# Attention scores: both banks' products inside each group of turned scores

## What was changed

Beside the turned products of a group, TensorE now issues the first product of both straight banks after the first two turned products, and the second product of both after the last two. Before, only bank 0's products stood in the group, and both of bank 1 followed as a run of their own. The wait for the reading of bank 1 moves with its first product. The group's signal to ScalarE is sent at its last turned product as before.

```diff
                 p = 2 + 2 * turned_pair(j, n)
-                first = score(i, c + 1, u, 2 * (1 - q)) if beside else iter(())
+                beside = [score(i, c + 1, u, 2 * (1 - q) + e) for e in range(2)] if beside else []
                 for k in range(2):
                     for g in (2 * q, 2 * q + 1):
                         head = slice(32 * g, 32 * g + 32)
                         last = pe.matmul(ps[:, p + g % 2, k * D:(k + 1) * D], kst[slot][head, b, hg, k * P:(k + 1) * P],
                                          qst[slot][head, b, hg, :], start=True, stop=True)
-                    scored = next(first, None)
-                last.then_inc(t_full, 1)
-                if beside:
-                    scored.then_inc(s_full, 1)
-                    scores(i, c + 1, u, 1 - q, (1,))
+                    if k:
+                        last.then_inc(t_full, 1)
+                    for one in beside:
+                        scored = next(one)
+                        if k:
+                            scored.then_inc(s_full, 1)
```

## The program it belongs to

```python
q = _rope(q, d_rope)          # 8 heads, 8 values each, 256 positions
k = _rope(k, d_rope)
scores = jnp.einsum('bhqd,bhkd->bhqk', q, k) / jnp.sqrt(jnp.float32(kc))
p_attn = jax.nn.softmax(scores, axis=-1)
out = jnp.einsum('bhqk,bhkd->bhqd', p_attn, v)
```

## Where the time went without the edit

| | before |
|---|---|
| median of three runs | 286.79 us |
| the profiled execution's own time | 286.72 us |
| its span | 284.8 us |
| TensorE products (PE) busy | 223.1 us, 78% |
| VectorE (DVE) busy | 230.0 us, 81% |
| ScalarE (ACT) busy | 194.0 us, 68% |
| reductions of the straight scores, L1050 | 128, 81.8 us busy, 686 ns each |
| TensorE's granted clock, 150 to 170 us / 170 to 250 us | 0.76 / 1.00 |

### Its profile

The page is one execution under the profiler, slowest core; times in us unless marked ns, Lnnn a source line. Parts: engine busy times, 40 slices in busy tenths (PEclk is TensorE's granted clock), DMA queues, the critical chain, the costliest instruction groups (busy, mean ns, idle before and its releaser), DMA issues.

```text
span 284.8 us, 5685 instructions
## 1 busy us (share of the span) xinstructions
PE 223.1 (78%) x2053; PEld 120.3 (42%) x2058; DVE 230.0 (81%) x454; ACT 194.0 (68%) x276; POOL 103.9 (36%) x149
## 2 busy tenths in 40 slices
PE   0097437977585794685979999999999999998994
PEld 0053224442453643532442434343434343347993
DVE  3949995998699999999897698979797988636663
ACT  2539233468889889683466788878797878874552
POOL 6980993000014003655445172636454910100000
PEclk9999859999989898567595799999999999999999
DMA  6960000008302200010100101010101010000111
GB/s 210 400 230 1 0 0 2 0 1 321 121 3 55 96 2 0 10 46 0 30 24 22 36 10 49 16 48 17 42 23 43 26 37 3 1 2 2 37 55 58
DMA packets 12466, 14.80 MB, mean 52 GB/s; under 512 B 2248, under 2 KB 10520, under 8 KB 12440
## 3 DMA queue, kind: packets, MB, share of 16 engines
q1 hardware_dynamic: 12440, 14.46, 15.8%
HBM read 10.17 MB, written 1.05 MB: 39 GB/s over the span
## 4 chain that ended last, share of the span: by engine, by line
PE 43%; DVE 42%; ACT 6%; issue 4%; DMA 2%; SPq 1%; POOL 0%; DVEq 0%; ACTq 0%
DVE mx L1050 12%; PE ps L1521 8%; PE ps L1733 5%; PE ps L1503 4%; PE ps L1472 4%; DVE pp L986 3%; DVE xc L917 3%; PE ps L1320 3%; DVE hh L989 3%; PE ps L1408 2%; PE ps L1744 2%; PE ps L1449 2%; DVE am L1011 2%; DVE bb L973 1%; PE ps L1300 1%
## 5 line engine op out<-in xcount | busy, mean ns | idle before, releaser
L1050 DVE TENSOR_REDUCE mx<-ps 128x2 f16<-128x512 f32 x128 | 81.8, 686 | 15.4 <-PE ps L1472 14.6
L1472 PE MATMUL ps<-xpp 31*128 31x256 f16 x256 | 44.4, 291 | 6.3 <-DVE mx L1050 5.0
L453 POOL TENSOR_TENSOR taps<-taps,ropet 128x512 f32<-128x512 f32 x16 | 20.6, 1286 | 55.7 <-ACT taps L631 46.7
L744 ACT ACTIVATE xc<-ps 128x1024 f32<-128x1024 f32 x32 | 30.6, 1003 | 6.0 <-PE ps L1503 6.0
L1320 PE MATMUL ps<-W,xq 128*128 128x512 bf16 x91 | 24.7, 417 | 5.6 <-ACT xq L555 1.9
L1503 PE MATMUL ps<-xpp 32*128 32x256 f16 x256 | 27.4, 284 | 1.2 <-ACT xc L744 0.9
L1521 PE MATMUL ps<-xc,dtt 128*32 128x256 f32 x256 | 22.8, 421 | 0.0
L1472 PEld LDWEIGHTS ps<-xpp 31*128 31x128 f16 x256 | 12.8, 94 | 22.4 <-DVE mx L1050 21.0
L744 ACT ACTIVATE al<-ps 128x1024 f32<-128x1024 f32 x16 | 16.4, 1025 | 6.2 <-PE ps L1503 6.2
L744 ACT ACTIVATE pp<-ps 128x1024 f32<-128x1024 f32 x16 | 16.4, 1024 | 4.9 <-PE ps L1503 4.9
L1503 PEld LDWEIGHTS ps<-xpp 32*128 32x128 f16 x256 | 8.4, 93 | 22.4 <-issue 8.7
(11 more groups left out here) (173 smaller groups left out, 560.0 us busy)
## 6 DMA issues: line engine op xcount, KB each, us to landing
xpp<-xpp SPq DMA_DIRECT2D x96, 32.0 KB, 1.9
W<-w_x SPq DMA_DIRECT2D x1, 2048.0 KB, 12.1
W<-w_gate SPq DMA_DIRECT2D x1, 2048.0 KB, 7.5
X<-x_in SPq DMA_DIRECT2D x2, 512.0 KB, 4.5
W<-w_dt SPq DMA_DIRECT2D x1, 1024.0 KB, 7.5
W<-w_lin SPq DMA_DIRECT2D x1, 1024.0 KB, 10.0
X<-ctx_in SPq DMA_DIRECT2D x1, 1024.0 KB, 5.8
out<-R SPq DMA_DIRECT2D x8, 128.0 KB, 1.7
```

The costliest lines, as they stand in the source:

```text
L453: pool.tensor_tensor(tqk[:, n], tqk[:, n], ropet[:], ALU.mult).then_inc(qk_add[n], 1)
L744: act.activation(pt[2 * u + q], ps[:, p:p + 2, :], ACT.Exp).then_inc(e_ok, 1)
L1050: dve.tensor_reduce(mx[b][:, hg, :, 2 * pair + e], ps[:, e, :].rearrange("p (q k) -> p q k", q=2), AX, ALU.max, negate=True).then_inc(s_re ...
L1472: yield pe.matmul(ps[:, g % 2, q * D:(q + 1) * D], qst[slot][head, b, hg, q * P:(q + 1) * P], kst[slot][head, b, hg, :], start=True, stop= ...
```

## Expected

It took VectorE and TensorE to feed each other through two score banks: 1.2 us lost per tile, 0.2 to 0.3 returned, net about 0.9, seven tiles 6 us, taken as 5. It predicted 292.0 us, range 287.0 to 298.0.

## Measured

Run time went up by 4.8%.

The changed kernel took 300.33 us, the median of three runs (299.99 to 301.5), against 286.79 us before: a ratio of 1.0482, with a 95% interval of 1.0439 to 1.0525. The profiled execution's span is 299.6 us, against 284.8 us.

What follows compares the result with a forecast made beforehand.

Steps and rivals of the forecast that it cites:

- alternate filling is lost: Attention steps scoring a next tile: neither score bank is full when VectorE comes free, a 0.3 to 0.45 us gap per pair.
- Three bare boundaries: Within VectorE's runs of four and six reductions, one and two boundaries pay in full: 3 x 0.39 = 1.2 us per tile.
- small operations cover the gap: At most other pair boundaries VectorE has small operations, or already idles 0.53 or 0.88 us behind TensorE.
- the missing run of its own: Where VectorE already idles behind TensorE, dropping bank 1's separate run of products gives back 0.2 to 0.3 us per tile.
- the net: Loss per tile after the return: about 0.9 us, over seven tiles 6 us.
- the lower clock of the first tiles: In the first tiles the lower granted clock may hide some loss, so 5 us is taken instead of 6.
- The strongest way to the other side: TensorE sets most pairs; four products per group save 0.1 us in each of 56 pairs, ending at 281 us; faster 0.13.

## Afterwards

### Why the prediction had the direction right and the size wrong

The main cause: the new order puts the second product of bank 0 behind the wait for bank 1. VectorE reads the two banks one after the other, as a pair of reductions, so no bank is full when it finishes a pair, and where it has nothing else to do it stands for about 0.42 us. With bank 0's second product moved ahead of that wait, and all other straight products left in the group, the kernel took 286.48 us (0.9981 of before, 0.9945 to 1.0018). With the turned products freed of the wait instead, and bank 0's second product left behind it, it stayed at 298.91 us (1.039 of before).

In what follows a step is the work on one tile, with eight pairs of reductions, and a boundary between two pairs is bare where VectorE has no other operation there and does not already wait for TensorE.

**That alternate filling is lost and each bare boundary pays 0.3 to 0.45 us: right as a mechanism, a little low in size.** The gaps at full clock are 0.42 and 0.49 us in the trace of the changed kernel.

**Three bare boundaries, 1.2 us per tile: nearly right.** With the new order only in the groups that fill those three, a step of 13.52 us became 14.83, so 1.31 us, and the kernel took 296.75 us against 287.09.

**That at most other boundaries small operations cover the gap: right on the whole, wrong at one.** Ahead of the fourth pair two operations of 0.35 and 0.43 us cover it: the stretch from there to the small operation after the sixth grew no more with all groups changed (5.41 us) than with the bare ones alone (5.42). But two operations of 0.17 and 0.15 us in front of the second pair are shorter than the gap, and I booked nothing for the rest; with the new order at that boundary too, the stretch around it grew by another 0.25 us per step.

**That the missing run of its own gives back 0.2 to 0.3 us per tile: wrong, and the step that failed.** Before, the two products of bank 1 stood in the program behind the rest of the group, and I took them for time that TensorE spends on its own wherever TensorE sets the pace. There they already ran beside the group, as in the kernel before ahead of a pair for which VectorE waited 0.52 us:

```profile
173.45 0.28 PE L1503 MATMUL ps<-xpp 32*128 32x256 f16 x2
...
173.46 0.29 PE L1472 MATMUL ps<-xpp 31*128 31x256 f16 x2
...
173.57 0.27 PE L1503 MATMUL ps<-xpp 32*128 32x256 f16 x2
173.58 0.28 PE L1472 MATMUL ps<-xpp 31*128 31x256 f16 x2
```

Two straight products (L1472) start with the first two turned ones (L1503) and two with the last two, which is already what the change prescribes, because bank 1 had been read by then (at 173.39 us). In every step of that trace at full clock, the groups ahead of its last pair and of the next step's first pair start in this order. So there was no time of its own to save. With the new order only in the groups where small operations cover the gap or VectorE waits for TensorE anyway, a step grew by 0.18 us (the next one shrank by 0.07) and the kernel took 287.07 us against 287.09.

So the net is 1.73 us per step at full clock, not 0.9: 0.1 more at the bare boundaries, 0.25 at the half-covered one, and some 0.4 to 0.5 for the return that did not come. Seven steps of 1.73 make 12.1 of the 13.5 us.

**That the lower clock of the first tiles hides some of it, 5 instead of 6 us: the first step did lose less, but the sum was off the other way.** From its first pair to that of the next step, the first of the seven steps lost only 0.64 us (from 15.36 to 16.00), at a granted clock of 0.68 over 148 to 164 us in both kernels. In the kernel before, TensorE was granted full clock, 2.4 GHz, from 164 us on. The windows of the kernel after (the columns: length, then busy time and instruction count of PE, PEld, DVE, ACT and POOL, granted clock, DMA share, GB/s) show it falling again, more than once:

```profile
164.00:180.00 16.00, 15.05 (x166) 5.97 (x164) 12.20 (x23) 11.20 (x15) 6.61 (x9) 0.79 0.10 26
...
196.00:212.00 16.00, 14.50 (x168) 5.97 (x167) 12.48 (x24) 11.66 (x16) 6.92 (x10) 0.89 0.11 29
212.00:228.00 16.00, 14.17 (x177) 5.96 (x176) 12.65 (x24) 12.12 (x17) 7.29 (x11) 1.00 0.11 29
228.00:244.00 16.00, 14.96 (x146) 5.41 (x148) 10.79 (x19) 9.58 (x13) 10.01 (x9) 0.68 0.08 22
```

A mean of 0.68 is a mix of the two levels, 1.2 and 2.4 GHz. Before the last of these falls, products were in flight for 14.17 of 16 us, against 15.61 of 16 in the same window of the kernel before, which kept its clock. The seven steps, each from its first pair to that of the next (the last to the end of its reductions), lost 0.64, 2.73, 1.72, 1.80, 1.70, 3.73 and 1.88 us. These are 14.2 of the 14.8 us by which the spans of the two profiled executions differ. The second and the sixth, which lie mostly in the windows of 0.79 and 0.68, lost 1.0 and 2.0 us more than a step at full clock. By that estimate the falls cost some 3 us in this execution, against the 1.1 us that the first step lost less.

The clock also fell again in the other two kernels with gaps (0.70 over 228 to 244 us with the new order only at the bare boundaries, 0.79 over 180 to 196 us with the turned products freed), and in neither of the two without. The Trainium skill, page "TensorE: Matmul & The Clock Gate", section "A second HAM failure mode: psum-queue depth-cycling", tells of a kernel in which frequent short idle times between groups of products make the clock swing between its levels; these rows fit that. That the gaps bring the clock down, and that the fallen clock is what the two steps lost more, is argued from the traces; no run held the clock while keeping the gaps.

**The strongest way to the other side, that TensorE sets most pairs and four products in one group save 0.1 us each: no run shows such a saving.** With all products in the group and no gap, the kernel took 286.48 us, the same as before within the interval (0.9945 to 1.0018).

### What to carry to other kernels

With two banks between a producer and a consumer, ask of each write not only when its bank comes free but what stands ahead of it in the producer's order: one write behind the other bank's wait turns two buffers into one. Finish the bank that is free before the first write that waits for the other. In pricing such a gap, count every boundary in the consumer's timeline, those only partly covered too, and book a return for a removed run only where the trace shows that run standing alone.

### What the runs showed of the hardware

Four straight and four turned products can stand in one group without measurable cost: with both products of bank 0 issued ahead of the first that waits for bank 1, the kernel took 286.48 us against 287.09, and a group in which nothing waited had two turned and two straight products starting within 0.01 us, and again 0.12 us later. From that kernel's timeline:

```profile
190.31 0.28 PE L1504 MATMUL ps<-xpp 32*128 32x256 f16 x2
...
190.32 0.28 PE L1472 MATMUL ps<-xpp 31*128 31x256 f16 x2
...
190.43 0.27 PE L1504 MATMUL ps<-xpp 32*128 32x256 f16 x2
190.44 0.28 PE L1472 MATMUL ps<-xpp 31*128 31x256 f16 x2
```

In the program of this kernel three straight products stand ahead of the last two turned ones; the rows have two of them at 190.32 us and the other two only at 190.44, behind the turned ones of 190.43. So products that wait for nothing did not all start in program order here. In the changed kernel a product that stood behind a waiting one did not pass it (198.48 to 199.09 us).

And the price of a small stall may come twice: in the kernel before, TensorE held full clock from 164 us on, while in each of the three kernels with gaps of about 0.4 us the granted clock fell again during the attention, to 0.68 over 16 us in the changed one. The traces show the two together, not that one brings the other.
